# Attention: the numerators of the heads are gathered by SBUF-to-SBUF copies on ScalarE's queue, in place of picking matmuls

## The chip, the cores and the metric

The kernel runs on one core of one Trainium2 chip. The metric is the device time of one execution in microseconds. The core has five engines with an instruction stream each: TensorE (PE), VectorE (DVE), ScalarE (ACT), GpSimd (POOL) and SyncE (SP). They wait for each other on semaphores. SyncE, ScalarE and GpSimd can issue DMAs, which 16 data engines carry out; in rows of the profile such an issue stands under SPq, ACTq or POOLq.

## What is computed

Four layers follow one another on x, of shape 8 x 256 x 512: a cross attention, a mixture of experts with 64 experts, an mLSTM attention and a second feed-forward layer with dense and expert parts. The change touches the first:

```python
def _L0_xattn_ref(target, source, target_mask, source_mask, Wq, bq, Wk, bk, Wv, bv):
    q = jnp.einsum('oc,bct->bot', Wq, target) + bq[None, :, None]
    k = jnp.einsum('oc,bcs->bos', Wk, source) + bk[None, :, None]
    v = jnp.einsum('oc,bcs->bos', Wv, source) + bv[None, :, None]
    q = q.reshape(b, HEADS, HEAD_DIM, t)
    k = k.reshape(b, HEADS, HEAD_DIM, s)
    v = v.reshape(b, HEADS, HEAD_DIM, s)
    dot = jnp.einsum('bhdt,bhds->bhts', q, k) / math.sqrt(HEAD_DIM)
    mask = target_mask[:, :, :, None] * source_mask[:, :, None, :]
    dot = mask * dot - (1.0 - mask) * NEG
    amap = jax.nn.softmax(dot, axis=-1) * mask
    out = jnp.einsum('bhts,bhds->bhdt', amap, v)
    return out.reshape(b, HEADS * HEAD_DIM, t)

...
x = x + jnp.tanh(g_xattn[0]) * _L0_xattn_ref(_layernorm(x, axis=-1), ctx_2048, mask_Bx1x2048_fk1, mask_Bx1x2048_fk1, L0_xattn_Wq, L0_xattn_bq, L0_xattn_Wk, L0_xattn_bk, L0_xattn_Wv, L0_xattn_bv)
```

There are 8 batches, 256 channels in 16 heads of 16, and 512 positions on both sides.

## The kernel before

`program` runs the stages one after the other. `project` writes q and k, split into three bf16 parts each, to DRAM, and keeps the values in SBUF; then `attend` computes the attention. All that is said here is in `attend`.

The 8 x 16 heads are worked in NN = 32 groups of GH = 4 heads. A group n goes through a pipeline of steps j = 0 to 35, written once as a function `step` for each engine. The first 8 steps and the last 4 are written out, the 24 between run in a loop of 6 turns of 4 steps. In step j:

- TensorE computes the score maxima of group j: 16 matmuls (`maximum`, L692), one for each head and each 128 queries, into `ps_m`, a ring of BANKS = 3 PSUM banks. VectorE reads each with a maximum over the row (L797) and frees the bank.
- TensorE turns the 16 negated maxima of group j - 1 (L743), ScalarE copies them to `mrow` (L782), GpSimd splits them into bf16 parts (L567 to L571), stores them to DRAM (L578) and loads them back as extra rows of `Q` (L582). With them the scores of step j + 1 come out with the maximum already subtracted.
- TensorE computes the scores of group j - 2 (`scores`, L701): four quarters s with two halves each, so eight halves of two matmuls into the two buffers of `ps_s`. ScalarE takes the exponential of each half (L770). The scores of a half wait until the exponential two halves earlier has freed its buffer.
- TensorE multiplies the exponentials with the values (`values`, L713), one quarter late. The four heads of a group are laid into four column strips of 32 of the array, so head h comes out in partitions 32h to 32h + 31 of `ps_o`: 16 rows of numerators, a row that holds the softmax denominator and 15 unused ones. After the last quarter, in step j for group j - 3, ScalarE copies `ps_o` to one of the four tiles of `O` (L777), after half 1 of the step.

Two groups, a pair i, fill the 128 channels of one tile of x. So each odd step from j = 5 on finishes a pair. Before the change it does so this way: at the end of its third quarter (s = 2) TensorE multiplies the two `O` tiles with a matrix of zeros and ones, `sel`, which brings the 2 x 4 x 16 numerator rows together in 128 partitions (L753, two fp32 matmuls); the result lies in a bank of `ps_m`, at the place PICK_AT in the ring, and VectorE multiplies it with the gate and the reciprocals of the denominators, `rden`, in L813, after the reads of 14 of the step's 16 maxima. GpSimd multiplies with the mask (L596) and adds to x (L599).

The denominators take another way. SyncE stores the four rows of `O` to DRAM in each step (L643), loads those of a pair as `dens` in the even step (L648), VectorE takes the reciprocal at the end of the even step (L807), and in the odd step SyncE stores them (L636), waits for the store, and loads them spread over 128 partitions as `rden` (L638). In SyncE's order these stand behind the fourteen loads of `Q` and `K` for group j + 2 (L611, L615), which it issues at the end of each step, as soon as the step's last scores are there:

```python
                q = j + 2
                if within(q, RING, NN):
                    sp.wait_ge(scored, 8 * q - 24)
                    load(q, (u + 2) % RING, 2 * g + u // 2 + 1, g + (u + 2) // RING)
```

The place of a maximum in the ring of banks leaves out two places, one for the turned maxima and one for the picked numerators. The third maximum of the last quarter (k = 14) falls on the bank of the picked numerators and waits for L813:

```python
    TURN_AT, PICK_AT = HC, 3 * HC + 1
    def place(k):
        return k + (k >= HC) + (k >= 3 * HC)
```

## Time and profile before

| | |
|---|---|
| median of 3 runs | 2490.35 us (2487.59 to 2493.75) |
| profiled execution | 2492.66 us, its span 2491.0 us |
| TensorE busy | 2024.4 us, 81% |
| VectorE busy | 1159.6 us, 47% |
| GpSimd busy | 947.6 us, 38% |
| ScalarE busy | 851.6 us, 34% |

These are shares of the whole span, over all layers. `attend` takes the stretch from about 164 us (the first load) to 623 us. In 50 us of its middle, 300 to 350, TensorE is busy 48.56 us at its full clock, VectorE 42.40, ScalarE 32.58 and GpSimd 16.80. Times in rows of a timeline are microseconds from the start of the span; a row gives the start, the length, the engine, the line and the operation with what it writes and reads, and in brackets the idle time of the engine just before and what ended it. Matmuls overlap, so the distance between their starts tells more than their length.

### The profile page before, as it was taken

The numbers are of one execution on the slowest core, as the hardware profiler recorded it, in microseconds if no ns is written. First come the engines' busy times: TensorE is split into PE (matmuls) and PEld (weight loads), VectorE is DVE, ScalarE is ACT, GpSimd is POOL, SyncE is SP. The second block draws the span as 40 slices with busy tenths as digits, with TensorE's granted clock in tenths as the row PEclk, the third lists the DMA queues.
The fourth block names the chain that finished last, engine by engine and source line by source line (L and its number), as shares of the span: only waits on it lengthen the run. The fifth ranks groups of instructions, "written<-read, shape, count | busy, mean of one in ns | idle before, by whom it ended". The sixth has DMA issues, their size and how long they took to land. (4 is left out here: it accounts for less than half of the span.)

```text
span 2491.0 us, 32924 instructions
## 1 busy us (share of the span) xinstructions
PE 2024.4 (81%) x9076; PEld 1222.7 (49%) x9076; DVE 1159.6 (47%) x2115; ACT 851.6 (34%) x1574; POOL 947.6 (38%) x1015
## 2 busy tenths in 40 slices
PE   4758999997669999971949995499999999799950
PEld 2422223222555555531934543488787878555520
DVE  6977888884561111115325555633333333111325
ACT  1115666665212222210125553133333333235323
POOL 2322333332054444434413433454545454322226
PEclk9978999999689999995555555599999999899985
DMA  4453434341529999986866651980101000382238
GB/s 149 163 122 68 94 91 93 90 89 41 203 70 285 296 299 304 305 211 192 246 164 120 124 114 40 321 328 0 51 0 51 0 18 0 114 296 93 89 93 147
DMA packets 250023, 347.14 MB, mean 139 GB/s; under 512 B 36572, under 2 KB 151740, under 8 KB 249916
## 3 DMA queue, kind: packets, MB, share of 16 engines
q1 hardware_dynamic: 198052, 263.79, 36.1%
q0 software_dynamic: 26416, 57.20, 10.0%
q10 hardware_dynamic: 25472, 25.17, 4.1%
q8 instruction: 37, 0.61, 0.1%
q14 instruction: 46, 0.38, 0.0%
HBM read 240.64 MB, written 105.43 MB: 139 GB/s over the span
## 5 line engine op out<-in xcount | busy, mean ns | idle before, releaser
L797 DVE TENSOR_REDUCE sm_negm<-sm_ps_m 128x1 f32<-128x512 f32 x512 | 329.5, 688 | 79.5 <-PE sm_ps_m L692 77.5
L770 ACT ACTIVATE sm_P<-sm_ps_s 128x1024 f32<-128x1024 f32 x256 | 248.2, 1021 | 143.5 <-PE sm_ps_s L701 142.1
L2586 POOL TENSOR_TENSOR dn_wp<-dn_w,dn_wm 128x1024 fp32r<-128x1024 f32 x64 | 154.2, 2409 | 245.2 <-DVE dn_wm L2527 245.2
L692 PE MATMUL sm_ps_m<-sm_K,sm_Q 105*128 105x512 bf16 x512 | 182.1, 398 | 39.2 <-DMA sm_K<-scr_mk 22.5
L2471 PE MATMUL dn_ps_g<-dn_dT,dn_wp 128*128 128x512 f32 x768 | 187.0, 393 | 29.2 <-POOL dn_wp L2586 29.1
L2457 PE MATMUL dn_ps_o<-dn_wdp,dn_hp 128*128 128x512 f32 x768 | 184.8, 390 | 5.5 <-DVE dn_hp L2547 5.5
L2541 DVE TENSOR_TENSOR dn_h<-dn_g,dn_ps_u 128x512 f32<-128x512 f32 x64 | 44.0, 688 | 304.2 <-ACT dn_g L2503 304.2
L2471 PE MATMUL dn_ps_u<-dn_dT,dn_wp 128*128 128x512 f32 x768 | 184.5, 389 | 0.0
L1572 PE MATMUL m0e_ps_g<-m0e_wgu,m0e_xeT 128*128 128x384 f32 x512 | 176.9, 489 | 0.0
L2471 PEld LDWEIGHTS dn_ps_g<-dn_dT,dn_wp 128*128 128x128 f32 x768 | 145.4, 190 | 61.0 <-issue 28.8
L2457 PEld LDWEIGHTS dn_ps_o<-dn_wdp,dn_hp 128*128 128x128 f32 x768 | 143.9, 188 | 36.7 <-issue 6.6
L701 PE MATMUL sm_ps_s<-sm_Q,sm_K 108*128 108x512 bf16 x512 | 153.7, 382 | 7.4 <-DMA sm_Q<-scr_mx 6.9
L2471 PEld LDWEIGHTS dn_ps_u<-dn_dT,dn_wp 128*128 128x128 f32 x768 | 144.2, 188 | 29.9
L1515 POOL DMA_INDIRECT scr_y<-m0e_oe,m0e_idx x64 | 101.8, 1591 | 138.1 <-DVE m0e_oe L1639 89.3
L2818 PE MATMUL f1e_ps_g<-f1e_wgu,f1e_xeT 128*128 x312 | 142.9, 601 | 2.1 <-SPq L2774 2.1
L713 PE MATMUL sm_ps_o<-sm_P,sm_Vg 128*32 128x512 f32 x1024 | 136.4, 604 | 0.7 <-ACT sm_P L770 0.7
L1630 DVE SCALAR_TENSOR_TENSOR m0e_h<-m0e_ps_g,m_tab,m0e_sg 128x192 f32<-128x192 f32 x64 | 26.8, 418 | 235.3 <-ACT m0e_sg L1609 235.3
L692 PEld LDWEIGHTS sm_ps_m<-sm_K,sm_Q 105*128 105x128 bf16 x512 | 49.3, 98 | 169.5 <-DVE sm_negm L797 77.4
L2315 DVE SCALAR_TENSOR_TENSOR mx_C<-mx_ps_s,mx_D 128x384 f32<-128x384 f32 x128 | 69.3, 555 | 123.7 <-POOL mx_D L2060 70.9
L1591 PE MATMUL m0e_ps_d<-m0e_wdn,m0e_hT 96*128 96x512 f32 x256 | 120.3, 593 | 0.0
L1572 PEld LDWEIGHTS m0e_ps_g<-m0e_wgu,m0e_xeT 128*128 128x128 f32 x512 | 93.8, 193 | 51.9 <-issue 1.6
L2060 POOL TENSOR_SCALAR_AFFINE_SELECT mx_D<-mx_D 128x256 f32<-128x256 f32 x128 | 55.0, 454 | 165.3 <-ACT mx_D L2218 165.3
(369 smaller groups left out, 3553.0 us busy)
## 6 DMA issues: line engine op xcount, KB each, us to landing
m0e_wgu<-in_L_ffn_wg SPq DMA_DIRECT2D x64, 384.0 KB, 6.6
m0e_wgu<-in_L_ffn_wu SPq DMA_DIRECT2D x64, 384.0 KB, 8.1
m0e_wdn<-in_L_ffn_wd SPq DMA_DIRECT2D x64, 384.0 KB, 6.6
sm_Q<-scr_qs SPq DMA_DIRECT2D x192, 64.0 KB
sm_K<-scr_ks SPq DMA_DIRECT2D x192, 64.0 KB
mx_ks<-scr_xT ACTq DMA_DIRECT2D x24, 512.0 KB, 12.7
mx_qs<-scr_xT SPq DMA_DIRECT2D x24, 512.0 KB
scr_o<-f1e_oe SPq DMA_DIRECT2D x39, 256.0 KB, 2.0
```

The source lines that it names most:

```text
L692: nc.tensor.matmul(ps_m[:, bank(place(k)), :], Q[0:MAXROW, u, h, t * P:t * P + P], Kk[0:MAXROW, u, h, :], start=True, stop=True).then_inc( ...
L701: last = nc.tensor.matmul(ps_s[:, hp, h, :], Kk[0:NROW, w, 2 * hp + h, s * P:s * P + P], Q[0:NROW, w, 2 * hp + h, :], start=True, stop=True)
L713: last = nc.tensor.matmul(ps_o[32 * h:32 * h + 32, :], Vg[:, w % 2, s, h, :], Pe[:, 2 * (s % 2) + h // 2, h % 2, :], start=(s == 0), stop= ...
L770: nc.scalar.activation(Pe[:, 2 * (s % 2) + hp, :, :], ps_s[:, hp, :, :], ACT.Exp)\
L797: nc.vector.tensor_reduce(negm[:, u % 2, k:k + 1], ps_m[:, bank(place(k)), :], AX.X, ALU.max, negate=True).then_inc(m_read, 1)
L1515: pool.indirect_dma_start(out=S[f"y{u % 2}"], out_offset=bass.IndirectOffsetOnAxis(ap=idx[:, u, 0:1], axis=0), in_=oe[:, u % RING, :], in_ ...
L1572: last = nc.tensor.matmul(ps_g[:, u % 2, 0:2 * I], xeT[:, u % 2, c * P:c * P + P], wgu[:, u, :, c * I:c * I + I], start=(c == 0), stop=(c ...
L1591: last = nc.tensor.matmul(ps_d[:, u % 2, :], hT[:, u % 2, c * P:c * P + P], wdn[:, u, c, :], start=(c == 0), stop=(c == 1))
L2457: ins = nc.tensor.matmul(ps_o[:, t, :], hp[:, u, a, t * P:t * P + P], wdp[:, u, b, :], start=(first and j == 0), stop=(last and j == 2))
L2471: ins = nc.tensor.matmul(ps[:, u, :], wp[:, u, a, j, c, :], dT[:, q % 2, b, c, :].bitcast(F32R), start=(c == 0 and k == 0), stop=(c == HC ...
L2586: nc.gpsimd.tensor_tensor(wp[:, u, 1], w[:, :, :, bass.ds(P * ic, P)], wm[:], ALU.subtract)\
L2818: last = nc.tensor.matmul(ps_g[:, n % 2, 0:2 * I], xeT[:, n % 2, c * P:c * P + P], wgu[:, e, :, c * I:c * I + I].rearrange("p a k i -> p ( ...
```

## The change

The selector matrix, the picking matmuls and their semaphore are gone. In each step from j = 3 to 34, after half 2 of the exponentials, ScalarE issues four DMAs on its own queue. Each copies the 16 numerator rows of one head, 2 KB a row, from a tile of `O` to their place in a new tile `num` in SBUF. L813 reads `num` instead of the PSUM bank, after waiting for eight copies, four from each of the two groups of its pair. The place in the ring of banks stays left out, but nobody writes it, and the maxima do not wait for L813 any more.

```diff
-    TURN_AT, PICK_AT = HC, 3 * HC + 1
+    TURN_AT, SPARE_AT = HC, 3 * HC + 1
...
-        sel = r.sb("sel", [P, 2, P])
+        num = r.sb("num", [P, 2, T])
...
-        picked = r.sem("picked")
+        num_in = [r.sem(f"num_in{c}") for c in range(4)]
...
         @block.gpsimd
-            nc.gpsimd.memset(sel[:], 0.0).then_inc(made, 1)
             nc.gpsimd.memset(Vg[:], 0.0).then_inc(made, 1)
-            pool.wait_ge(made, 2)
-            for q in range(2):
-                v = sel[:, q, 64 * q:64 * q + 64].rearrange("p (j d) -> p j d", j=GH)
-                nc.gpsimd.affine_select(out=v, in_=v, compare_op=ALU.not_equal, fill=1.0, base=0,
-                                        pattern=[[-32, GH], [-1, HD]], channel_multiplier=1).then_inc(made, 1)
-            pool.wait_ge(made, 4)
+            pool.wait_ge(made, 1)
...
         @block.tensor
             def bank_read(n, g, u, at):
                 at -= BANKS
-                if at == PICK_AT:
-                    if u % 2 == 1 and within(n, 5, NN + 4):
-                        pe.wait_ge(num_read, 2 * g + u // 2 - 1)
-                        return
+                if at == SPARE_AT:
                     at -= BANKS
...
-                    if s == HC - 2 and u % 2 == 1 and within(j, 5, NN + 4):
-                        if within(j, 0, NN):
-                            bank_read(j, g, u, PICK_AT)
-                        elif within(i, 1, NI):
-                            pe.wait_ge(num_read, i)
-                        pe.wait_ge(o_copied, 2 * i + 2)
-                        for q in range(2):
-                            last = nc.tensor.matmul(ps_m[:, bank(PICK_AT), :], sel[:, q, :], O[:, 2 * (u // 2 % 2) + q, :],
-                                                    start=(q == 0), stop=(q == 1))
-                        last.then_inc(picked, 1)
...
         @block.scalar
+                    if half == 2 and within(j - 3, 0, NN):
+                        c, q, b = (u - 3) % 4, (u - 3) % 2, (u - 3) // 2 % 2
+                        act.wait_ge(o_copied, j - 2)
+                        for h in range(GH):
+                            act.dma_start(num[64 * q + HD * h:64 * q + HD * h + HD, b, :],
+                                          O[32 * h:32 * h + HD, c, :]).then_inc(num_in[(u - 3) % 4], 16)
...
         @block.vector
-                        dve.wait_ge(picked, i + 1)
+                        for q in range(2):
+                            dve.wait_ge(num_in[2 * b + q], 16 * GH * g)
                         dve.wait_ge(rden_in, 16 * i + 16)
...
-                        nc.vector.scalar_tensor_tensor(out=res[:, b, :], in0=ps_m[:, bank(PICK_AT), :], scalar=gate[:, 0:1],
+                        nc.vector.scalar_tensor_tensor(out=res[:, b, :], in0=num[:, b, :], scalar=gate[:, 0:1],
                                                        in1=rden[:], op0=ALU.mult, op1=ALU.mult).then_inc(num_read, 1)
```

On ScalarE, in an even step of the loop, these are the instructions around half 2 before the change (L770 the exponentials, L777 the copy of `ps_o`, L782 that of the turned maxima):

```order
L770 ACTIVATE sm_P<-sm_ps_s 128x1024
L773 REGISTER_ALU
L776 REGISTER_ALU
L777 ACTIVATE sm_O<-sm_ps_o 128x512
L779 REGISTER_ALU
L782 ACTIVATE sm_mrow<-sm_ps_m 16x128
L769 REGISTER_ALU
L770 ACTIVATE sm_P<-sm_ps_s 128x1024
L769 REGISTER_ALU
L770 ACTIVATE sm_P<-sm_ps_s 128x1024
```

And after it, from half 2's exponential (now L749) on:

```order
L748 REGISTER_ALU
L749 ACTIVATE sm_P<-sm_ps_s 128x1024
L761 DMA sm_num<-sm_O 16x512 x4
L748 REGISTER_ALU
L749 ACTIVATE sm_P<-sm_ps_s 128x1024
```

Four DMA issues stand between the exponentials of halves 2 and 3; nothing else moved on this engine.

On TensorE, at the end of the third quarter of an odd step, before the change:

```order
L692 MATMUL sm_ps_m<-sm_K,sm_Q 128x512
L713 MATMUL sm_ps_o<-sm_P,sm_Vg 32x512 x4
L683 REGISTER_ALU
L751 ISA
L753 MATMUL sm_ps_m<-sm_O,sm_sel 128x512 x2
L683 REGISTER_ALU
L692 MATMUL sm_ps_m<-sm_K,sm_Q 128x512
```

And after it (the maxima are now L682, the value matmuls L703):

```order
L682 MATMUL sm_ps_m<-sm_K,sm_Q 128x512
L703 MATMUL sm_ps_o<-sm_P,sm_Vg 32x512 x4
L673 REGISTER_ALU
L682 MATMUL sm_ps_m<-sm_K,sm_Q 128x512
```

The picking and its two waits are gone, and the first maximum of the last quarter follows the value matmuls directly, as in an even step.

## Rows read from the trace of the kernel before

**Rows 1.** Timeline of TensorE, 414 to 434 us, an odd step.

```profile
419.88 0.28 PE L743 MATMUL sm_ps_m<-ident,sm_negm 128*16 128x128 f32 x1
...
425.65 1.98 PE L753 MATMUL sm_ps_m<-sm_O,sm_sel 128*128 128x512 f32 x4
427.47 0.38 PE L692 MATMUL sm_ps_m<-sm_K,sm_Q 105*128 105x512 bf16 x1
...
429.95 0.61 PE L692 MATMUL sm_ps_m<-sm_K,sm_Q 105*128 105x512 bf16 x2 [1.01 <-DVE sm_res L813]
...
432.80 0.60 PE L692 MATMUL sm_ps_m<-sm_K,sm_Q 105*128 105x512 bf16 x2
```

**Rows 2.** Timeline of VectorE in the same step.

```profile
427.89 1.34 DVE L797 TENSOR_REDUCE sm_negm<-sm_ps_m 128x1 f32<-128x512 f32 x2 [2.05 <-PE sm_ps_m L692]
429.15 0.74 DVE L813 SCALAR_TENSOR_TENSOR sm_res<-sm_ps_m,gate,sm_rden 128x512 f32<-128x512 f32 x1
```

**Rows 3.** Timeline of all engines, 406 to 435 us: the even step before, and after.

```profile
406.45 1.94 ACT L770 ACTIVATE sm_P<-sm_ps_s 128x1024 f32<-128x1024 f32 x2 [2.08 <-PE sm_ps_s L701]
...
408.43 0.28 PE L743 MATMUL sm_ps_m<-ident,sm_negm 128*16 128x128 f32 x1
...
409.39 1.94 ACT L770 ACTIVATE sm_P<-sm_ps_s 128x1024 f32<-128x1024 f32 x2
...
412.23 1.94 ACT L770 ACTIVATE sm_P<-sm_ps_s 128x1024 f32<-128x1024 f32 x2 [0.90 <-PE sm_ps_s L701]
412.25 0.60 PE L701 MATMUL sm_ps_s<-sm_Q,sm_K 108*128 108x512 bf16 x2
...
434.32 0.28 PE L743 MATMUL sm_ps_m<-ident,sm_negm 128*16 128x128 f32 x1
```

**Rows 4.** Line L773 on ScalarE's sequencer, 400 to 420 us: ns least/median/most, first and last start.

```profile
L773 ACTq ALU_OP  x2: 35/35/35, 407.1 to 418.6; - x2
```

**Rows 5.** Timeline of SyncE's issues in the odd step.

```profile
422.62 0.35 SPq L636 DMA_DIRECT2D scr_rden<-sm_rdens  x1
425.46 0.64 SPq L638 DMA_DIRECT2D sm_rden<-scr_rden  x1
```

**Rows 6.** Timeline of all engines, an earlier odd step and the tail.

```profile
321.81 0.64 SPq L638 DMA_DIRECT2D sm_rden<-scr_rden  x1
...
326.32 0.61 PE L692 MATMUL sm_ps_m<-sm_K,sm_Q 105*128 105x512 bf16 x2 [1.22 <-DVE sm_res L813]
...
615.42 0.62 SPq L638 DMA_DIRECT2D sm_rden<-scr_rden  x1
619.01 0.75 DVE L813 SCALAR_TENSOR_TENSOR sm_res<-sm_ps_m,gate,sm_rden 128x512 f32<-128x512 f32 x1 [5.11 <-DMA sm_rden<-scr_rden]
```

**Rows 7.** The same view, the last odd step with maxima.

```profile
574.61 0.63 SPq L638 DMA_DIRECT2D sm_rden<-scr_rden  x1
...
584.76 0.74 DVE L813 SCALAR_TENSOR_TENSOR sm_res<-sm_ps_m,gate,sm_rden 128x512 f32<-128x512 f32 x1
```

**Rows 8.** DMA issues by line, whole span: ns least/median/most, first and last start.

```profile
L615 SPq DMA_DIRECT2D sm_Q<-scr_mq x32: 284/297/348, 169.7 to 564.2; - x32
L302 ACTq DMA_DIRECT2D scr_ks<-pj_parts x16: 378/442/501, 47.2 to 158.8; - x16
L643 SPq DMA_DIRECT2D scr_den<-sm_O x32: 496/510/636, 216.7 to 610.1; - x32
L638 SPq DMA_DIRECT2D sm_rden<-scr_rden x16: 612/641/652, 242.8 to 615.4; - x16
```

**Rows 9.** Timeline in the mLSTM stage, where SyncE and ScalarE issue three loads each.

```profile
1459.74 1.38 SPq L2032 DMA_DIRECT2D mx_qs<-scr_xT  x3
1459.75 1.45 ACTq L2032 DMA_DIRECT2D mx_ks<-scr_xT  x3
```

**Rows 10.** A two-operand operation of VectorE by line (as rows 8); GpSimd's timeline after L813.

```profile
L437 DVE TENSOR_TENSOR pj_rest<-pj_full,pj_parts x16: 681/1671/1678, 43.3 to 154.0; 128x512 f32<-128x512 f32 x16
...
429.98 1.27 POOL L596 TENSOR_TENSOR sm_res<-sm_res,sm_tmb 128x512 f32<-128x512 f32 x1 [2.81 <-DVE sm_res L813]
```

More of the change, by code:

```diff
@@ L666, in _ @@
         def _(pe):
[L667 removed]
+            pe.wait_ge(made, 1)
             def bank_read(n, g, u, at):
                 at -= BANKS
[L672 to L675 removed]
+                if at == SPARE_AT:
                     at -= BANKS
```

3 lines of the change are left out of this document (1 added, 2 removed).

## The prediction

> **What bounds the kernel now.** The diff touches one stage, the attention of the first layer (`attend`), so I read the timeline engine by engine there: 32 steps that begin with maxima on TensorE, then a tail of four. TensorE comes first [rows 1, 3]: from one turn of the maxima (L743) to the next pass 419.88 - 408.43 = 11.45 us where the step is even, and TensorE has no hole in it worth the name; where it is odd, 434.32 - 419.88 = 14.44 us. The 3.0 us between them are the picking: the picking matmuls stand at 425.65 and the next maximum starts at 427.47, 1.82 us later, and then the maximum at 429.95 waits 1.01 us more for VectorE's L813, because the picked numerators sit in a bank of `ps_m` that this maximum needs. VectorE [rows 2] reads the two maxima of this quarter, then starts L813 at 429.15.
>
> What else ends at that point? L813 also needs `rden`, the spread reciprocals, which SyncE loads at the end of a long chain of its own: fourteen loads of Q and K, the store of the reciprocals (422.62), the wait for it, the load of `rden` (425.46) [rows 5]. From that issue to the start of L813 pass 3.69 us. Is `rden` there long before? No. In another step [rows 6] `rden` is asked for at 321.81, and the maximum that L813 holds starts at 326.32, so L813 itself 0.80 us earlier as at 429.95, at 325.52: a gap of 3.7 us again, but TensorE's wait for L813 has grown from 1.01 to 1.22 us. There `rden` was late by 0.2 us. And in the tail [rows 6], where nothing competes, L813 is put down to `rden` and starts 619.01 - 615.42 = 3.59 us after the issue. So `rden` lands some 3.6 to 3.9 us after its issue and is, today, just in time. The picking on TensorE and the chain on SyncE end within a few tenths of a microsecond of each other.
>
> **What the removal of the picking gives.** Sixteen steps pick; fourteen of them (j = 5 to 31) stand inside the loop of maxima. Without the matmuls the two maxima before L813 come 1.82 us earlier, so VectorE wants to start L813 at 429.15 - 1.82 = 427.3 instead of 429.15. But SyncE's chain starts at the end of the even step's scores, not at anything that the change moves, so `rden` is still there only at 425.46 + 3.7 = 429.15 or so. L813 starts where it started. What is gained is behind it: the bank of the numerators is no longer shared, so the odd step's last two maxima are issued while VectorE waits, and the next step's first one too. The next step's fourth maximum is held by VectorE's read of its first (three banks), which comes after L813 (0.74 us) and three reads of (429.15 - 427.89)/2 = 0.63 us each, 2.65 us with the signal. Before it starts one maximum (0.22 us) after 432.80, that is 3.87 us after L813. Gain 3.87 - 2.7 = **1.15 us** in each of 13 odd steps, 15.0 us. In the last odd step of the loop there are no loads left, `rden` is asked for at 574.61 and used at 584.76 [rows 7]; there the whole 1.82 + 1.01 = 2.8 us go. Together 17.8 us.
>
> **What the copies cost ScalarE.** Each of 32 steps (j = 3 to 34) gets four DMA issues between the exponentials of halves 2 and 3. Their price here is in no row, an SBUF-to-SBUF copy of 16 partitions does not exist before. The nearest [rows 8]: SyncE's mask rows 0.30 us, ScalarE's own stores 0.38 to 0.50 with a median of 0.44 for `ks`, the store from `O` itself 0.51, the spreading of `rden` 0.64. I take ScalarE's own queue, 0.44 and 0.04 between, four in D = 1.9 us; the ends are 1.3 and 2.7 us.
>
> How much of D does TensorE see? The sequencer of ScalarE runs ahead of its arithmetic: the register instruction of L773, which stands behind the exponential of half 1, ran at 407.1 [rows 4], while the exponentials of halves 0 and 1, 406.45 to 408.39 [rows 3], were still at work. So I let the issues begin when half 2's exponential starts, at 409.4 [rows 3]. The copy of `O`, which they wait for, ended before. Half 3's exponential then starts 0.1 us after the fourth issue, 409.4 + 1.9 + 0.1 = 411.4, and lasts 1.02, to 412.4. TensorE wants that bank at 412.25 [rows 3]. Stall **a = D - 1.73 = 0.17 us**, with D from 1.3 to 2.7 zero to 0.97; I take 0.2. Queued behind the four issues on ScalarE are this exponential and the five after it; ScalarE has 0.90 us of idle time in each quarter [rows 3] to make it good, so nothing else is late. In the 13 odd steps a costs nothing, since TensorE would wait for `rden` anyway (1.8 us of cover). In the 14 even steps and in j = 3 and 31 it counts: 16 x 0.2 = 3.2 us.
>
> **What they cost SyncE.** In an odd step the issues fall on 420.9 to 422.8 (0.97 us after L743, as in the even step), beside SyncE's loads, and any delay there moves `rden` and L813. When both queues issued together [rows 9], three issues took 1.38 us on SyncE and 1.45 on ScalarE; so both ran at 0.46 to 0.5 us apiece, side by side. I put the delay at c = 0.1 us, 1.3 us over 13 steps.
>
> The Trainium skill, Perfetto Trace Analysis, section on DMA instructions with hardware descriptor generation, says that the generator is locked for exclusive use while one sequencer uses it and that the wait for the lock lies inside the recorded issue. By that rule the two queues would take turns; the rows 9 show both at almost their lone pace. The sum goes by the rows, the rule is the slower rival below.
>
> **Small terms.** L813 now reads two SBUF operands, no PSUM one. Beside a busy GpSimd such an operation went from 0.68 to 1.67 us (L437) [rows 10]; one microsecond in 14 steps would eat the gain. But GpSimd sits idle 2.81 us before L596, waiting for L813 itself, and does so after the change too: no cost. The copies are issued 8 us before L813 is due and need some 3 us, so the new wait on `num_in` is never last. They bring 128 KB a step, while the loads of a step bring 852. The dropped selector and the earlier `made` are hidden by the wait for the first loads. GpSimd's own chain, which splits the maxima and lays them into `Q`, starts from `mrow`, which ScalarE writes before the copies; it passes no new queue. In the tail one pick is on the path (-1.8) and half 3's exponential is late by D + 0.1 - 0.97 = 1.0 us: -0.8 net; the last `rden` chain hides the rest.
>
> **Sum.** -17.8 - 0.8 + 3.2 + 1.3 = **-14.1 us**. The profiled execution took 2492.66 us (span 2491.0), 2.3 us over the median of the three runs, 2490.35; I subtract from the median: 2476.3 us, say 2476. With D at its two ends, 2472 and 2488.
>
> **Rivals.**
> *The issues wait for the running exponential.* If a DMA issue starts only once half 2's exponential is over, a grows by 0.97 us. For it: no row shows an issue during an activation. Against: rows 4. Price 16 x 0.97 = 15.5 us, which uses up the gain: 2492, no change.
> *The two queues take turns (slower).* SyncE's four issues beside ScalarE's are then each 0.44 us longer, `rden` and L813 come 1.8 us later in each of 13 odd steps: +22 us instead of +1.3, in all 2476 + 22 = 2498; where the even steps' copies also meet loads, D is 3.5 us there and up to 1.7 us more is lost in each, to about 2525. It turns slower once SyncE loses over 1.2 us in an odd step. For it: the rule above, and that ScalarE's second and third issue in rows 9 are somewhat longer than the first. Against: 1.38 us for three.
> *`rden` does not hold L813.* Then all 2.8 to 3.0 us of each odd step go, less a in both kinds of step: 14 x 2.8 + 0.8 - 30 x 0.2 = 34 us, 2456. For it: nothing but that its landing is not recorded. Against: rows 6.
> *A dearer kind of copy.* Above D = 2.7 (0.64 us an issue) every further 0.1 us an issue costs 16 x 0.4 = 6.4 us.
>
> **How the numbers follow.** Forecast, 2472 to 2484 around 2476: 0.53. Issues behind the exponential, or D near 2.7, 2485 to 2493: 0.24. Turns or dearer copies, 2494 to 2525: 0.16. `rden` not holding, 2450 to 2468: 0.07. Two in ten may be left out: 2464 to 2500. A measurement of this kernel tells about 0.3%, 7.5 us, from no change, so faster is below 2482.9: 0.57; slower is above 2497.8: 0.15; between them 0.28.
>
> **What the changed profile would show.** L753 gone; even steps 11.5 to 11.7 us between turns, odd ones about 13.3. L813 with idle time ahead of it put down to the load of `rden`, about 1.5 to 1.8 us, and still 3.6 to 3.9 us after L638's issue (by its new line). TensorE's wait for L813 at the third maximum gone, a wait of 1.3 us in its place at the second maximum of the next step, for VectorE's reads. On ScalarE's queue 128 issues of about 0.44 us, the first within 0.1 us of the start of half 2's exponential; if it starts a microsecond later, the first rival holds. SyncE's loads of an odd step at 0.48 us apiece; near 0.9 for four of them means turns. The prediction is wrong if TensorE waits over half a microsecond for the exponential of half 3 in even steps, or if L813 starts without waiting for `rden`.

## The result, and the profile after

| | before | changed |
|---|---|---|
| median | 2489.38 us (20 runs) | 2498.16 us (20 runs) |
| ratio to before, 95% interval | | 1.0038 [1.0022, 1.0054] |
| span of the profiled execution | 2491.0 us | 2498.6 us |

The changed kernel is slower by 0.38%, some 9 us, where 2476 us was forecast: a gain was expected and a loss came. The time lies inside the range (2464 to 2500), near its upper end.

In the traces the last L813 (now L799) starts at 619.01 us before [rows 6] and at 629.17 after, 10.2 us later, so the loss lies in the stage that the diff touches; the later stages vary by a few microseconds from one execution to the next. First the groups of TensorE's instructions by line, from 240 to 570 us, the loop proper. Columns: line, engine, operation, tiles, shapes, count | busy us, mean ns | idle us before them and what ended it. Before:

```profile
L692 PE MATMUL sm_ps_m<-sm_K,sm_Q 105*128 105x512 bf16 x407 | 138.6, 381 | 13.6 <-DVE sm_res L813 13.6
L701 PE MATMUL sm_ps_s<-sm_Q,sm_K 108*128 108x512 bf16 x404 | 120.4, 378 | 0.0
L753 PE MATMUL sm_ps_m<-sm_O,sm_sel 128*128 128x512 f32 x52 | 25.8, 618 | 0.0
```

The same view after:

```profile
L682 PE MATMUL sm_ps_m<-sm_K,sm_Q 105*128 105x512 bf16 x398 | 138.4, 383 | 3.9 <-DVE sm_negm L782 3.6
L691 PE MATMUL sm_ps_s<-sm_Q,sm_K 108*128 108x512 bf16 x399 | 120.2, 382 | 29.2 <-ACT sm_P L749 19.7 <-DMA sm_Q<-scr_mx 9.6
```

The picking (L753, 25.8 us) and the wait for L813 (13.6 us) are gone, as the diff says. In their place the scores, which had not waited in this stretch, wait 29.2 us: 19.7 for an exponential and 9.6 for something that the prediction did not have, GpSimd's load of the maxima's rows (`sm_Q<-scr_mx`). The maxima wait 3.9 us, nearly all of it for VectorE's reads; the prediction had 1.3 us of that in each of 13 odd steps.

The even step of the changed kernel, timeline of all engines:

```profile
437.46 0.28 PE L733 MATMUL sm_ps_m<-ident,sm_negm 128*16 128x128 f32 x1
...
438.43 1.02 ACT L749 ACTIVATE sm_P<-sm_ps_s 128x1024 f32<-128x1024 f32 x1
438.43 2.66 ACTq L761 DMA_DIRECT2D sm_num<-sm_O  x4
...
441.21 2.86 ACT L749 ACTIVATE sm_P<-sm_ps_s 128x1024 f32<-128x1024 f32 x3 [1.76 <-PE sm_ps_o L703]
442.29 0.61 PE L691 MATMUL sm_ps_s<-sm_Q,sm_K 108*128 108x512 bf16 x2 [0.85 <-ACT sm_P L749]
```

It answers to [rows 3]. The four copies are issued from the instant at which half 2's exponential (L749) starts, and they hold the sequencer for 2.66 us. Half 3's exponential starts 0.12 us behind the last one, 2.78 us after half 2's, where 1.02 was enough before. TensorE wants the bank that half 3's exponential reads, and waits 0.85 us for it. That is over the half microsecond which the prediction named as a sign that it is wrong. (The bracket at 441.21 names a matmul that had long ended; what held this exponential is the row of issues above it.)

The odd step, same view:

```profile
423.85 0.28 PE L733 MATMUL sm_ps_m<-ident,sm_negm 128*16 128x128 f32 x1
...
424.64 0.38 SPq L604 DMA_DIRECT2D sm_Q<-scr_qs  x1
424.81 1.02 ACT L749 ACTIVATE sm_P<-sm_ps_s 128x1024 f32<-128x1024 f32 x1
424.82 2.45 ACTq L761 DMA_DIRECT2D sm_num<-sm_O  x4
...
425.11 0.38 SPq L604 DMA_DIRECT2D sm_K<-scr_ks  x1
...
425.69 0.32 SPq L608 DMA_DIRECT2D sm_Q<-scr_mq  x1
...
428.46 0.61 PE L691 MATMUL sm_ps_s<-sm_Q,sm_K 108*128 108x512 bf16 x2 [0.64 <-ACT sm_P L749]
...
429.82 0.64 SPq L631 DMA_DIRECT2D sm_rden<-scr_rden  x1
...
430.79 0.52 POOL L575 DMA_DIRECT2D sm_Q<-scr_mx  x1 [2.80 <-DMA scr_mx<-sm_mparts]
...
432.09 0.33 SPq L604 DMA_DIRECT2D sm_Q<-scr_qs  x1
...
433.54 0.75 DVE L799 SCALAR_TENSOR_TENSOR sm_res<-sm_num,gate,sm_rden 128x512 f32<-128x512 f32 x1 [1.33 <-DMA sm_rden<-scr_rden]
...
434.00 0.60 PE L691 MATMUL sm_ps_s<-sm_Q,sm_K 108*128 108x512 bf16 x2 [0.34 <-DMA sm_Q<-scr_mx]
```

It answers to [rows 1, 2, 5]. L799 now waits for `rden`, 1.33 us, 3.7 us after the load's issue, as forecast. But look at 432.09: the next step's fourteen loads start 2.27 us after the load of `rden`. Before, the first of them stood at 429.12, where the load of `rden` was issued at 425.46 [rows 5]: 3.66 us. A timeline row of SyncE before:

```profile
429.12 0.34 SPq L611 DMA_DIRECT2D sm_Q<-scr_qs  x1
```

These loads wait for TensorE's last scores of the step, and TensorE reaches them earlier since it no longer picks. The experiments show what that does.

The next table has the times between turns of the maxima (L743 before, L733 after) in us, over the 13 odd and 13 even steps from j = 5 to 30, worked out from the timeline rows of the turns. The wait for the maxima's rows is TensorE's sum over 240 to 570 us. The last column is the mean granted clock of TensorE over the odd steps and over the even ones: 1.00 is its full 2.4 GHz, 0.50 its lower level of 1.2 GHz, and a value between them means that it ran at the lower level for a part of the time.

| | odd, mean (median) | even, mean (median) | pair | first load after `rden`'s, median | L813 after `rden`'s load, median | wait for maxima's rows | granted clock, odd / even |
|---|---|---|---|---|---|---|---|
| before | 14.48 (14.44) | 11.46 (11.45) | 25.94 | 3.82 | 3.94 | 0 | 1.00 / 1.00 |
| changed | 13.98 (13.75) | 12.51 (12.48) | 26.49 | 2.33 | 3.99 | 9.6 | 0.99 / 1.00 |
| e1 no copies | 14.34 (14.75) | 11.72 (11.50) | 26.06 | 1.89 | 4.30 | 18.8 | 0.94 / 0.98 |
| e2 one per half | 15.26 (15.84) | 11.84 (11.74) | 27.10 | 1.77 | 5.02 | 21.2 | 0.92 / 0.97 |
| e3 three copies | 15.49 (16.34) | 12.10 (11.89) | 27.59 | 1.74 | 5.00 | 24.3 | 0.92 / 0.97 |
| e7 as e2, loads held | 12.72 (12.54) | 12.30 (12.27) | 25.02 | 3.88 | 3.94 | 10.9 | 1.00 / 1.00 |
| e10 changed, loads held | 13.33 (13.41) | 12.81 (12.75) | 26.14 | 3.92 | 3.90 | 5.0 | 1.00 / 1.00 |
| e12 no copies, loads held | 12.32 (12.37) | 12.32 (12.37) | 24.64 | 3.90 | 3.74 | 10.9 | 1.00 / 1.00 |

In the changed kernel the pair of steps costs 0.55 us more than before, 7 us in 13 pairs; the rest of the 10.2 us lies at the ends of the stage (below).

### The profile page after: what moved, and what is told of

Read it like the earlier page. It is cut to its first block and busy times, and to the rows that moved or that the text cites. A ratio compares the mean times of both kernels' runs of the same rounds, so it can differ in the third digit from the quotient of the medians.

```text
span 2498.6 us, 32916 instructions
## 1 busy us (share of the span) xinstructions
PE 2009.5 (80%) x9011; PEld 1208.7 (48%) x9012; DVE 1162.2 (47%) x2115; ACT 852.8 (34%) x1574; POOL 946.9 (38%) x1012
## 5 line engine op out<-in xcount | busy, mean ns | idle before, releaser
L782 DVE TENSOR_REDUCE sm_negm<-sm_ps_m 128x1 f32<-128x512 f32 x512 | 328.7, 687 | 68.5 <-PE sm_ps_m L682 66.5
L749 ACT ACTIVATE sm_P<-sm_ps_s 128x1024 f32<-128x1024 f32 x256 | 249.3, 1023 | 144.7 <-PE sm_ps_s L691 104.1
L682 PE MATMUL sm_ps_m<-sm_K,sm_Q 105*128 105x512 bf16 x512 | 185.3, 401 | 28.5 <-DMA sm_K<-scr_mk 22.3
L703 PE MATMUL sm_ps_o<-sm_P,sm_Vg 128*32 128x512 f32 x1024 | 138.4, 613 | 0.0
L682 PEld LDWEIGHTS sm_ps_m<-sm_K,sm_Q 105*128 105x128 bf16 x512 | 49.9, 98 | 172.5 <-DVE sm_negm L782 94.6
```

The source lines that it names most:

```text
L682: nc.tensor.matmul(ps_m[:, bank(place(k)), :], Q[0:MAXROW, u, h, t * P:t * P + P], Kk[0:MAXROW, u, h, :], start=True, stop=True).then_inc( ...
L703: last = nc.tensor.matmul(ps_o[32 * h:32 * h + 32, :], Vg[:, w % 2, s, h, :], Pe[:, 2 * (s % 2) + h // 2, h % 2, :], start=(s == 0), stop= ...
L749: nc.scalar.activation(Pe[:, 2 * (s % 2) + hp, :, :], ps_s[:, hp, :, :], ACT.Exp)\
L782: nc.vector.tensor_reduce(negm[:, u % 2, k:k + 1], ps_m[:, bank(place(k)), :], AX.X, ALU.max, negate=True).then_inc(m_read, 1)
```

## The experiments

The theories after the result. **Theory 1:** two separate losses: the four issues in a row stall TensorE in every step, and the loads, which now start sooner, crowd the two loads (`rden`, 256 KB as it is written over 128 partitions, and the maxima's rows, 12 KB) that VectorE and TensorE wait for. **Rivals:** the copies themselves delay `rden` (the two queues get in each other's way), or the price is one of bytes or rows and not of issues.

**e1: no copies at all.** `num` is set to zero once, so the numerators are left out of the result. Against the changed kernel:

```diff
-                    if half == 2 and within(j - 3, 0, NN):
...
-                        for h in range(GH):
-                            act.dma_start(num[64 * q + HD * h:64 * q + HD * h + HD, b, :],
-                                          O[32 * h:32 * h + HD, c, :]).then_inc(num_in[(u - 3) % 4], 16)
...
-                        for q in range(2):
-                            dve.wait_ge(num_in[2 * b + q], 16 * GH * g)
```

> The changed kernel without its copies: ScalarE issues nothing, the tile num is set to zero once, L813's counterpart reads it without a wait for copies. So the attention's numerators are left out (zeros), all else is computed. Theory A, the copies cost by their issues on ScalarE and by delaying SyncE's chain: even steps (turn to turn) fall from 12.47 us back to 11.45, odd ones from about 13.7 to the 13.3 that the prediction gave, the wait of TensorE for the exponential of half 3 (0.6 to 0.9 us) is gone, the load of rden is issued 5.5 us after the turn as before the change instead of 5.95; together about 14 x 1.0 + 13 x 0.4 + the scattered long steps, some 20 to 24 us under the changed kernel, 12 to 15 us under the kernel before. Theory B, the loss sits in the new order of waits itself (bank places, rden pinning VectorE) and not in the copies: the time stays at or above the kernel before, even steps still over 12 us.

2483.05 us (10 runs), ratio to before 0.9972 [0.9946, 0.9998]; before in the same comparison 2491.93. Even steps are back at 11.50 in the median. But the odd step, forecast at 13.3 us without any stall, has a median of 14.75. One of them, timeline of all engines:

```profile
421.29 0.64 SPq L632 DMA_DIRECT2D sm_rden<-scr_rden  x1
...
421.61 0.60 PE L692 MATMUL sm_ps_s<-sm_Q,sm_K 108*128 108x512 bf16 x2
...
422.04 0.52 POOL L576 DMA_DIRECT2D sm_Q<-scr_mx  x1 [2.29 <-DMA scr_mx<-sm_mparts]
...
423.04 0.33 SPq L605 DMA_DIRECT2D sm_Q<-scr_qs  x1
...
426.69 0.75 DVE L792 SCALAR_TENSOR_TENSOR sm_res<-sm_num,gate,sm_rden 128x512 f32<-128x512 f32 x1 [3.54 <-DMA sm_rden<-scr_rden]
...
427.17 0.85 PE L692 MATMUL sm_ps_s<-sm_Q,sm_K 108*128 108x512 bf16 x2 [2.56 <-DMA sm_Q<-scr_mx]
...
428.50 1.06 PE L692 MATMUL sm_ps_s<-sm_Q,sm_K 108*128 108x512 bf16 x2
```

The loads start 1.75 us after `rden`'s. `rden` is there 5.40 us after its issue instead of 3.7 to 3.9, and TensorE starts on the 12 KB of maxima's rows 5.13 us after their issue. This is one of the two latest: in odd steps these rows land after 3.98 us in the median here, after 3.15 us before, and after 2.0 us in even steps of both. There are no copies here, so the crowding needs none.

The last row shown tells what such a wait costs besides: the same two matmuls take 1.06 us where they took 0.60 before it. TensorE's clock over these stretches (duration, busy time and count of matmuls, granted clock, share and GB/s of the DMA engines):

```profile
421.61:424.61 3.00, 3.00 (x17) 1.00 0.35 114
427.17:431.54 4.37, 4.29 (x15) 0.61 0.78 113
```

TensorE had idled 2.56 us, and of the 4.37 us that follow it spends a part at 1.2 GHz, although it is busy for 4.29 of them. Summed over the 26 steps of the table, the time at the lower clock takes up to 13.7 us of work at full clock from e1, 1.05 us a pair (for each step its length times what its granted clock lacks of 1.00; an upper estimate, since TensorE idles in some of that time). In the changed kernel it is 1.7 us, nearly all in one odd step of 16.07 us; before, it is nothing.

**e2: the copies spread, one after each of halves 2 to 5.**

```diff
-                    if half == 2 and within(j - 3, 0, NN):
...
-                        for h in range(GH):
+                    if 2 <= half < 2 + GH and within(j - 3, 0, NN):
+                        c, q, b, h = (u - 3) % 4, (u - 3) % 2, (u - 3) // 2 % 2, half - 2
+                        if h == 0:
+                            act.wait_ge(o_copied, j - 2)
```

> The same 128 copies, but one issue after each of halves 2, 3, 4 and 5 instead of four after half 2. Theory A (TensorE sees only what an unbroken row of issues exceeds 1.73 us by): an issue of 0.61 us lies within the 0.9 us that ScalarE idles in each quarter, or overlaps the running exponential; even steps go back to 11.45 to 11.6 us, no wait for the exponential of half 3; odd steps 13.3 to 13.7; 14 to 18 us under the changed kernel, 6 to 9 under the kernel before. Theory B (the copies' transfers do the harm by traffic): even steps stay near 12.4, since the bytes are the same. Theory C (each issue stops ScalarE for its whole length): even steps lose as much as before or more, spread over two quarters.

2498.57 us (12 runs), ratio 1.0024 [1.0003, 1.0046]. TensorE waits for no exponential any more, even steps fall to 11.74 in the median; the odd ones rise to 15.84. The stall was taken away and the time stayed: in the changed kernel it had also kept the loads back (first load 2.33 us after `rden`'s, here 1.77). The odd step, same view:

```profile
428.02 0.64 SPq L631 DMA_DIRECT2D sm_rden<-scr_rden  x1
...
429.70 0.33 SPq L604 DMA_DIRECT2D sm_Q<-scr_qs  x1
...
433.37 0.75 DVE L799 SCALAR_TENSOR_TENSOR sm_res<-sm_num,gate,sm_rden 128x512 f32<-128x512 f32 x1 [3.56 <-DMA sm_rden<-scr_rden]
...
433.75 0.60 PE L691 MATMUL sm_ps_s<-sm_Q,sm_K 108*128 108x512 bf16 x2 [2.48 <-DMA sm_Q<-scr_mx]
```

**e3: three of the four copies** (the fourth head's numerators are left out), together before half 3 as in the changed kernel.

```diff
-                        for h in range(GH):
+                        for h in range(GH - 1):
```

> Three of the four copies per step in one row after half 2; the fourth head's numerators are left out (zeros). Theory A: the row of issues is 1.85 to 2.0 us instead of 2.45 to 2.66, so TensorE's wait for half 3's exponential falls by the length of one issue, 0.6 us, to 0.1 to 0.3 us; even steps 11.6 to 11.9 us. Theory B (traffic): even steps fall by a quarter of the excess, from 12.47 to about 12.2.

2506.47 us, one execution beside before at 2491.93. Three issues take 1.80 to 2.04 us, and by a = D - 1.73 the stall is then 0.1 to 0.3 us: from 240 to 570 us TensorE waits for this exponential once, 0.2 us (waits under 0.15 us are not shown). So the stall goes about where the forecast's formula puts it. The time did not fall, since the odd steps grew as in e2.

**e4: what sets the price of an issue.** Each of the four positions in the ring copies in another form: L764 four of 16 rows of 2 KB, as in the changed kernel, L767 four of 16 rows of 1 KB, L770 four of 8 rows of 2 KB, L772 one of 64 rows of 2 KB. So some numerators are left out and some are not where they belong. The last three forms:

```diff
+                                act.dma_start(num[64 * q + HD * h:64 * q + HD * h + HD, b, 0:256], O[32 * h:32 * h + HD, c, 0:256]).then_inc(done, 16)
...
+                                act.dma_start(num[64 * q + HD * h:64 * q + HD * h + 8, b, :], O[32 * h:32 * h + 8, c, :]).then_inc(done, 16)
...
+                            act.dma_start(num[64 * q:64 * q + 64, b, :], O[0:64, c, :]).then_inc(done, 16)
```

> Price of an issue by its form, one form in each of the four steps of a loop turn: (u=0) four copies of 16 rows of 2 KB as in the change, (u=1) four of 16 rows of 1 KB, (u=2) four of 8 rows of 2 KB, (u=3) one of 64 rows of 2 KB. Parts of the numerators are left out or misplaced. If the price goes by bytes or descriptors, 1 KB rows and 8 rows cost clearly less than 0.61 us (0.4 to 0.5) and the one of 64 rows over 1 us. If it is a fixed price of an SBUF-to-SBUF copy, all forms cost 0.55 to 0.65 us and the step with one copy shows no wait of TensorE at all. Steps with cheaper rows of issues should show TensorE's wait shorter by just what the row is shorter.

2501.74 us, one execution. The issues by line, duration in ns least/median/most, then first and last start:

```profile
L764 ACTq DMA_DIRECT2D sm_num<-sm_O x32: 546/611/897, 223.4 to 607.3; - x32
L767 ACTq DMA_DIRECT2D sm_num<-sm_O x32: 514/611/945, 236.2 to 619.5; - x32
L770 ACTq DMA_DIRECT2D sm_num<-sm_O x32: 631/649/1186, 249.2 to 629.3; - x32
L772 ACTq DMA_DIRECT2D sm_num<-sm_O x8: 529/532/574, 212.0 to 594.3; - x8
```

Half the bytes: the same. Half the rows: rather more. One issue of four times the bytes: 0.53 us. The price goes by the issue.

This one execution also holds a comparison within itself. Of its odd steps, seven have four issues (16 rows of 1 KB) and six have the single one. Where the single one leaves TensorE no stall, the loads start 1.56 us behind `rden`'s instead of 2.32, L813's counterpart starts 5.45 us after that load instead of 3.91, the granted clock is 0.85 to 0.93 instead of 1.00, and the step takes 16.6 us instead of 13.5 (medians).

The changed kernel, same view as above:

```profile
L761 ACTq DMA_DIRECT2D sm_num<-sm_O x128: 514/611/1910, 213.7 to 622.3; - x128
```

And e2:

```profile
L761 ACTq DMA_DIRECT2D sm_num<-sm_O x128: 514/515/1107, 213.7 to 622.4; - x128
```

Spread out, the same issues cost 0.51 us; back to back 0.61, and one of them 1.91.

**e5: the changed kernel with `rden`'s chain started early.** SyncE stores the reciprocals between the fourth and the fifth of the fourteen loads of the even step, not behind them.

```diff
+                    if k == 2 and between is not None:
+                        between()
...
-                    load(q, (u + 2) % RING, 2 * g + u // 2 + 1, g + (u + 2) // RING)
+                    load(q, (u + 2) % RING, 2 * g + u // 2 + 1, g + (u + 2) // RING, store_rden if pair else None)
```

> The changed kernel (four copies in a row) with the store of the reciprocals moved ahead, between the fourth and fifth of the loads that SyncE issues at the end of the even step; in the odd step SyncE then loads rden at once after the loads. Theory D: rden is issued some 3 us earlier and no longer holds VectorE, but GpSimd's load of the maxima's rows still meets the next loads, so TensorE's wait moves there: odd steps 12.5 to 14, even steps unchanged at 12.5. If rden alone held the odd step (the prediction's picture), odd steps become 12.5 like the even ones and the kernel is about 15 us under the changed one.

2489.86 us, one execution beside before at 2486.26. Odd steps 13.14 us in the mean (12.39 in the median), even 12.74 (12.36); TensorE still waits 19.5 us for the exponential, 26 times, from 240 to 570 us, and its granted clock falls to 0.80 to 0.90 in three of the 26 steps. With the stall in every step this version stays at the level of before.

**e6: e2 and e5 together.** The edits are the two above.

> One copy per half and the early store of the reciprocals. Prediction's picture: nothing holds the odd step, 11.5 us in both kinds, 35 us under the kernel before. Theory D: the waits for rden go, those for the maxima's rows stay at 1 to 2.5 us in each odd step, odd steps 12.5 to 14; 15 to 25 us under the kernel before.

2468.96 us (4 runs), ratio 0.9924 [0.9896, 0.9952]: faster than before. Odd steps 13.40, even 11.58 in the mean. The wait for the maxima's rows is still there, 17.1 us, and four odd steps of 15.1 to 15.9 us have a granted clock of 0.89; the other nine have 1.00 and a median of 12.1 us.

**e7: e2, with the loads held.** In an odd step SyncE waits for `rden` to have landed before it issues the fourteen loads; nothing else differs from e2.

```diff
                 if within(q, RING, NN):
                     sp.wait_ge(scored, 8 * q - 24)
+                    if u % 2 == 1 and within(j, 5, NN + 4):
+                        sp.wait_ge(rden_in, 16 * (2 * g + u // 2 - 2) + 16)
```

> The kernel with one copy per half, and SyncE waits in odd steps, before it issues the fourteen loads for group j + 2, until rden has landed; nothing else changes. Theory D (crowding: the loads, which now start 1.7 us after the load of rden instead of 3.7, share the data engines with it and with GpSimd's 12 KB load of the maxima's rows, so both land over 5 us after their issue): with the loads held back, L813's counterpart starts 3.7 to 4.0 us after the issue of the rden load instead of 5.0, TensorE's waits for the maxima's rows (24.5 us in 13 steps) mostly vanish, odd steps fall from 15.8 to 13.3 to 13.6, even ones stay near 11.5: about 25 us under the kernel with one copy per half, 15 under the kernel before. Theory E (the copies' own transfers slow rden and the rows): odd steps stay near 15.8, since the copies stay where they are; the held loads could only lengthen them.

2474.60 us (9 runs), ratio 0.9956 [0.9932, 0.9979], against e2's 1.0024 [1.0003, 1.0046]. Work is made to start later, and the kernel gets faster. Its odd step:

```profile
442.81 0.64 SPq L631 DMA_DIRECT2D sm_rden<-scr_rden  x1
...
446.91 0.75 DVE L801 SCALAR_TENSOR_TENSOR sm_res<-sm_num,gate,sm_rden 128x512 f32<-128x512 f32 x1 [0.93 <-DMA sm_rden<-scr_rden]
...
446.93 0.34 SPq L604 DMA_DIRECT2D sm_Q<-scr_qs  x1
```

`rden` is there after 4.1 us (5.35 in the step of e2), the loads follow it, and the odd step falls from 15.26 to 12.72 us in the mean. The even step pays 0.46 of it, with loads that come later: there TensorE now waits for the maxima's rows, 8.8 of its 10.9 us of that wait, which the expectation had as mostly gone. Since only the start of the loads was changed, the crowding is shown, and its price here is 27.10 - 25.02 = 2.08 us a pair. What TensorE waited for, 240 to 570 us (us in total, times, longest), in e2:

```profile
PE sm_ps_s L691 <- DMA sm_Q<-scr_mx: 21.2, 11, 3.1
PE sm_ps_m L682 <- DVE sm_negm L782: 6.3, 18, 0.7
```

And in e7:

```profile
PE sm_ps_s L693 <- DMA sm_Q<-scr_mx: 10.9, 17, 1.3
PE sm_ps_m L684 <- DVE sm_negm L784: 8.9, 26, 0.7
```

The waits themselves are 27.5 and 19.8 us, 7.7 apart, while 13 pairs are 27 us apart. The larger part of the price is the clock: e2 loses up to 20.5 us to it, 1.58 a pair, and e7 nothing in any of its 26 steps.

**e8: e6, with the loads of odd steps held until the maxima's rows have landed.**

```diff
+                    if u % 2 == 1 and within(j, 5, NN + 4):
+                        sp.wait_ge(m_rows[(u - 1) % RING], 16 * g + 16)
```

> As the kernel before this one in the list (one copy per half, early store), and SyncE holds its loads in odd steps until GpSimd's load of the maxima's rows has landed. Theory D: the rows land 2.1 us after their issue, TensorE waits for them 0 to 0.4 us, odd steps 11.5 to 12.2, even steps 11.5: 30 to 38 us (1.2 to 1.5%) under the kernel before. Theory E (traffic of the copies): odd steps stay over 14.

2476.48 us (9 runs), ratio 0.9943 [0.9924, 0.9963]: no better than e6, the intervals overlap. Odd steps improve (12.24 us in the mean against 13.40), even ones pay more than that (13.41 against 11.58), and what TensorE waits for under the name of these rows grows to 27.1 us. Holding the loads this long moves the wait to the even step: 20 us of it stand there.

**e9: the kernel before, with the edit of e5 alone.**

> The kernel before, picking matmuls and all, with one edit: the store of the reciprocals moves from behind SyncE's fourteen loads of the even step to a place between the fourth and the fifth of them. A control for e6_spread_rden_early: it asks how much of that version's gain needs the copies at all. The load of rden then stands some 2 us earlier. Theory 1 (the chain of rden ended together with the picking, and the picking still holds L813 at its own place 9.3 us after the turn): only the small part of L813's wait that was for rden goes, 0.2 to 0.5 us in 13 odd steps: 2 to 6 us under the kernel before, odd steps 14.0 to 14.4 us, even 11.45. Rival (the loads that now follow rden's store crowd the rows of the maxima): no gain or up to 10 us slower, and TensorE waits for the load of the maxima's rows, which it did once in the loop before.

2488.35 us (10 runs), ratio 0.9991 [0.9967, 1.0014]; before in this comparison 2492.16. Odd steps 14.44, even 11.45 in the median, with a granted clock of 1.00 in all. TensorE's groups, 240 to 570 us:

```profile
L700 PE MATMUL sm_ps_m<-sm_K,sm_Q 105*128 105x512 bf16 x406 | 138.4, 381 | 13.1 <-DVE sm_res L821 13.1
L709 PE MATMUL sm_ps_s<-sm_Q,sm_K 108*128 108x512 bf16 x406 | 121.0, 379 | 1.0 <-DMA sm_Q<-scr_mx 1.0
```

`rden` was asked for 2.16 us earlier (3.24 after the turn instead of 5.40), and L813 did not move: with the picking in place TensorE and VectorE alone set the 14.44 us. So an early `rden` is worth nothing before, and some 25 us together with the spread copies (e2 to e6, by the ratios 1.0%).

**e10: the changed kernel with the loads held as in e7.**

> The changed kernel with one edit: in odd steps SyncE waits, ahead of its fourteen loads, until rden has landed. The four copies stay together ahead of half 3's exponential. Theory 1 (two separate losses: a stall of 0.7 to 1.0 us for the exponential of half 3 in each step, and rden and the maxima's rows crowded by the loads): even steps stay at 12.3 to 12.6 us, odd steps go from 13.75 to 13.0 or below, TensorE's wait for the maxima's rows shrinks from 9.6 us to under 5, and the time falls by 5 to 12 us to about 2488. Rival (in the changed kernel the stall alone keeps the loads from crowding, so that the hold gains nothing): odd steps stay at 13.7 and the time at 2498; the held loads may come late for the step after next and add to it.

2491.07 us (10 runs), ratio 0.9998 [0.9974, 1.0021]. Odd steps 13.33 (13.98 in the changed kernel), even 12.81 (12.51), the wait for the maxima's rows 5.0 us instead of 9.6, the one for the exponential 18.0. The crowding costs the changed kernel 0.35 us a pair, far less than e2; its interval and the changed kernel's, [1.0022, 1.0054], just fail to meet. Against e7, which differs only in how the copies stand, the pair costs 26.14 - 25.02 = 1.12 us more: that is the price of four issues in a row, in two kernels that both keep the full clock in all 26 steps.

**e11: the spread copies, the early store and the held loads together.**

> Three edits on the changed kernel together: one copy after each of halves 2 to 5, the store of the reciprocals between the fourth and fifth load of the even step, and SyncE holds the loads of the odd step until rden has landed. Theory 1 (what is left in e6_spread_rden_early is the crowding of rden and the maxima's rows): L813's counterpart starts 3.9 us after the load of rden instead of 4.56, TensorE's wait for the maxima's rows falls from 18 us to under 10, odd steps from a mean of 13.4 to 12.5, and the time from 2469 to 2458 to 2464. Rival (in e6 the load of rden stands so early that the loads start no sooner than it lands in most steps, and the maxima's rows are crowded by the same loads in either order): within 4 us of e6's 2469.

2464.59 us (4 runs), ratio 0.9888 [0.9832, 0.9945]. The lowest median of a kernel that computes everything, though its interval holds e6's 0.9924: whether the hold adds to e6 stays open. The wait for the maxima's rows did not fall (17.5 us), and the pair (25.09) is that of e6 (24.98), so theory 1's expectation of under 10 us for that wait missed. So did that of 3.9 us from the load of `rden` to L813's counterpart; it was 4.61.

**e12: no copies, loads held** (numerators left out as in e1).

> The kernel without picking and without any copies (the numerators are left out of the result: num is set to zero once and never filled), as in e1_no_copies, with the hold added: SyncE's loads of an odd step wait until rden has landed. It prices the removal of the picking alone, with rden landing undisturbed. Theory 1 (the forecast's 13.3 us for an odd step failed because the loads crowded rden and the maxima's rows): L813's counterpart starts 3.9 us after the load of rden instead of 4.3 to 5.4, odd steps fall from a median of 14.75 to 12.5 to 13.3, even steps stay within 11.5 to 12.3, and the time falls from 2483 to 2470 to 2475. Rival (the copies are what moves the load of rden, and the crowding is small): odd steps above 14 and 2480 to 2485.

2461.22 us (4 runs), ratio 0.9882 [0.9827, 0.9938], against e1's 0.9972. `rden` lands after 3.74 us, odd and even steps are both 12.32 us. So the removal of the picking, with the loads held, is worth 25.94 - 24.64 = 1.30 us a pair. It is not quite the removal alone: the hold puts 9.2 us of waits for the maxima's rows into the 13 even steps. The time was expected at 2470 to 2475 us and came out lower. Against e12, four spread copies cost 25.02 - 24.64 = 0.38 us a pair (e7).

## Why the prediction was wrong, point by point

**What bounded the kernel before: right in size, not in its reading of `rden`.** That `rden` lands 3.6 to 3.9 us after its issue held wherever nothing crowds it: 3.94, 3.90 and 3.74 us in e7, e10 and e12. But "just in time", ending together with the picking, was only half true: e9 shows that the picking alone gives 14.44 us.

**The gain of the removal, 1.15 us in 13 odd steps: the condition failed, and that the size held with it restored is in part luck.** With `rden` undisturbed e12 gives 1.30 us a pair, but as 12.3 and 12.3 us, not as 13.3 and 11.5. The wait for VectorE's reads from which the 1.15 was worked out (put at the next step's fourth maximum in one place, at its second in another) was forecast at 1.3 us a step; in e12 it is 4.2 us in all from 240 to 570 us, some 0.3 a step. Without the hold (e1) the pair is 26.06, no gain at all; what e1 gains lies in the last odd step (10.58 us instead of 13.57) and in the tail (28.12 instead of 29.96). The step that failed is the sentence "SyncE's chain starts at the end of the even step's scores, not at anything that the change moves". The chain's start is indeed not moved, but what follows it on SyncE is: the fourteen loads behind `rden` wait for the last scores of the odd step, TensorE gets there earlier without the picking (7.44 us after the turn in e1 instead of 9.25, so 1.89 us behind `rden`'s load instead of 3.82), and they run into `rden` and the maxima's rows. With it fell the small term on GpSimd's own chain, "it passes no new queue": it passes none, but its load shares what carries the DMAs. I compared the bytes of the copies with those of the loads, and never asked when the loads would start.

**The granted clock: a term that the sum did not have.** Before, all 26 steps ran at 1.00. What the late rows cost beyond the wait is the clock that TensorE loses behind it: up to 1.05 us a pair in e1 and 1.58 in e2, against nothing in e7, e10 and e12. In the changed kernel itself it is small in the loop, 1.7 us.

The Trainium skill, DMA: Bandwidth & Descriptors, section Latency and other measured facts, puts the latency of HBM at 0.2 us on average and 2 us at high load, and makes it the main part of a DMA's fixed cost. The delays of e1 are within such a step: in the odd step shown `rden` comes 1.5 to 1.7 us later than undisturbed, and the maxima's rows land after 5.00 us where the median before is 3.15. Whether it is that latency or the queues of the DMA engines no run here tells apart.

**The price of the copies: the formula held, the term was mis-sized.** The first rival (issues wait for the running exponential) is out: the row of issues starts with half 2's exponential at 438.43 and 424.81. The formula a = D - 1.73 is at most 0.1 us over the measured stall in each of the 28 steps from j = 4 to 31: D = 2.45 gives 0.72, measured 0.64; 2.66 gives 0.93, measured 0.85; and in an early step, timeline of all engines of the changed kernel, 3.74 gives 2.01, measured 1.98:

```profile
226.11 3.74 ACTq L761 DMA_DIRECT2D sm_num<-sm_O  x4
...
231.03 0.61 PE L691 MATMUL sm_ps_s<-sm_Q,sm_K 108*128 108x512 bf16 x2 [1.98 <-ACT sm_P L749]
```

What failed is D, 1.9 us: I took the median price of ScalarE's stores, 0.44, where the nearest row was the store from `O` itself, 0.51 [rows 8], and did not allow for issues back to back costing more, 0.61. So a is 0.7 to 1.0 us and not 0.2; D reached the upper end that I had given, and e3 shows the stall go with it. Even steps came out at 12.48 in the median instead of 11.5 to 11.7: 1.03 us over those before, of which the stall is 0.88 in the mean. (1.03 - 0.2) x 13 = 10.8 us.

**Cover in the odd steps: not borne out.** "In the 13 odd steps a costs nothing": the step at 423.85 has both the stall of 0.64 us and L799's wait of 1.33 us for `rden`, so there VectorE is held by `rden` and not by the stall. But e10 and e7 differ only in how the copies stand, and the stall of 0.68 us in e10's odd steps and of 0.75 in its even ones goes with steps that are longer by 0.61 and 0.51 us. Were the odd steps covered, only the even ones would differ. Whether all of the 0.61 us is the stall, or a part the later start of `rden` and of the maxima's rows (next paragraph), no run tells apart.

**SyncE's delay, and the queues taking turns (the slower rival).** SyncE's loads stand at 424.64, 425.11 and 425.69 while ScalarE issues, 0.47 and 0.58 us apart. The four copies take 2.45 us there and 2.66 at 438.43, where SyncE issues only two short DMAs beside them (0.36 and 0.51 us); over the loop the medians are 2.47 us in odd steps and 2.67 in even ones. By the rule of the skill that the prediction quotes they would be dearer beside SyncE's; here they are not, though single issues of 1.1 to 1.9 us stand beside issues of SyncE (three in 32 steps) and are not explained. The time of that rival (2498) was met, by another cause.

The term c was forecast at 0.1 us for the delay of `rden` and L813. The reciprocals' store comes 2.91 us after the turn instead of 2.74 (c = 0.17 there), but the load of `rden` comes 5.94 us after it instead of 5.40 (medians), 0.54 later. Without copies (e1) it is 5.54, with spread ones (e2) 5.67. On GpSimd the store of the maxima's parts, ahead of the load of the rows, lands after 2.76 us in the odd steps of the changed kernel, against 1.97 before, 2.10 in e1 and 2.22 in e2, and the load of the rows is issued 6.93 us after the turn instead of 6.13, 6.31 and 6.43. So the rival that the copies themselves delay both chains is partly right: four in a row make the two loads start 0.4 to 0.6 us later than without any, and the crowding then makes them last longer. The sum had this at 0.1 us for `rden` and at nothing for GpSimd's chain.

**The tail, forecast -0.8 us, measured +3.0** (from the last turn to the last L799 32.99 us, before 29.96). In the tail there are no maxima, so TensorE comes to the next scores sooner and there is less cover. Timeline of all engines of the changed kernel there:

```profile
597.92 2.21 ACTq L761 DMA_DIRECT2D sm_num<-sm_O  x3
...
601.31 1.03 PE L691 MATMUL sm_ps_s<-sm_Q,sm_K 108*128 108x512 bf16 x2 [2.21 <-ACT sm_P L749]
...
613.41 0.60 PE L691 MATMUL sm_ps_s<-sm_Q,sm_K 108*128 108x512 bf16 x2 [2.23 <-ACT sm_P L749]
```

Two stalls of 2.2 us, where I had priced 1.0 in one step. The granted clock of the tail is 0.78 against 0.97 before. That is not what lengthens it: with the copies spread (e2) the clock is 0.82 there, and the tail takes 29.62 us.

**L799 on two SBUF operands: right.** 752 ns, before 0.74 to 0.75 [rows 2, 6].

**The account.** Forecast up to the last L813: -14.1 us. To it come the stall in even steps, 10.8; the odd steps, (13.98 - 13.43) x 13 = 7.2, where 13.43 is 14.48 - 1.15 + 0.1; the tail, 3.8; the first four steps, whose sum grew by 2.4, with the row of 3.74 us; and the last odd step, which gave 2.0 instead of 2.8. Together 25.0, so +10.9; measured +10.2. The 7.2 us of the odd steps are the term that the prediction had at nothing: in them stand, in place of most of the forecast wait for VectorE's reads, the 9.6 us of waits for the maxima's rows, whose load starts later by the copies and lasts longer by the crowding, and the one step at the lower clock. The runs do not divide these 7.2 us further; the hold alone takes 0.65 us off an odd step (e10) and gives 0.30 of it back in the even one.

## What to carry to other kernels

When an edit shortens the bounding engine's work, list every transfer whose start is released by that engine and ask which load that somebody waits for it will now run beside; then either hold the many loads until that one has landed (e7: -0.7% against e2) or issue it earlier (e6: -1.0%). Read TensorE's granted clock of each version before pricing a wait by its length: between e2 and e7 the lost clock weighed more than the longer waits. Count the issues of a DMA by their number, at the price of issues back to back, and put them where each one alone fits into the idle time of its engine. And where a stall is removed and nothing is gained (e2), look at what the stall held back.

## What the runs showed of the hardware that was not expected

- An SBUF-to-SBUF copy cost its issuer 0.51 to 0.53 us alone, from 16 rows as from 64, and 0.61 to 0.65 back to back, with 8 rows no cheaper than 16; one issue took 1.91 us.
- Large loads issued later made the kernel faster (e7 against e2), by 2.1 us a pair of steps. By the waits and the clock worked out above, most of it was TensorE's clock: a mean of 0.92 in e2's odd steps, where single waits reached 3.1 us, and 1.00 in e7's, where they reached 1.3. The longest wait alone does not tell it: e10 has one of 2.1 us and a clock of 1.00.
- After an idle stretch of 2.56 us (e1) TensorE, busy for 4.29 of the next 4.37 us, had a granted clock of 0.61 there, and a pair of matmuls took 1.06 us instead of 0.60.
- A 12 KB load issued 1.0 us ahead of a burst of fourteen loads, twelve of them of 64 KB, landed after 5.0 us (e1), where such loads land after 3.15 us before the change (median of odd steps) and 2.0 in even steps; and `rden`, issued 1.75 us ahead, was there after 5.4 instead of 3.7 to 3.9.
